# Attention with a quantized feed-forward block: where a unit's PV sums are normalized from, and how often the mask is kept

## The edit

At the third chunk of a unit VectorE now copies `pvO` and `pvD` to SBUF (`take`), and the first PV matmul of the next unit waits for the copies (`ocopy`). The reciprocal, as one instruction, and the multiply read the copies, and stand behind the later evacuations of the same slot. `tri_sb` holds each triangle once, 256 columns in place of 1,024, and the mask matmul reads it four times over a repeated axis. The first step of the `gamma` sums leaves four partial sums for each row instead of eight.

```diff
-        tri_sb = sb("tri_sb", [128, 1024], BF16)
+        tri_sb = sb("tri_sb", [128, 256], BF16)
...
+        o_sb = sb("o_sb", [128, 512], F32)
...
-                    moff = 0 if t == 0 else 512
+                    moff = 0 if t == 0 else 128
+                    tri = tri_sb[:, moff:moff + 128].unsqueeze(1).broadcast_to([128, 4, 128])
                     for par in range(2):
                         mm = tensor.matmul(out[:, par * 512:(par + 1) * 512], id_sb[:, :],
-                                           tri_sb[:, moff:moff + 512], start=False, stop=True)
+                                           tri, start=False, stop=True)
...
                 if third == 0 and u >= 1:
-                    tensor.wait_ge(sem["normd"], u)
+                    tensor.wait_ge(sem["ocopy"], u)
...
+            def take(u):
+
+                vector.wait_ge(sem["pv"], 3 * (u + 1))
+                vector.tensor_copy(o_sb[:, :], pvO[:, :])
+                vector.tensor_copy(den_sb[:, :], pvD[:, :]).then_inc(sem["ocopy"], 1)
+
             def normalize(u):
...
-                vector.wait_ge(sem["pv"], 3 * (u + 1))
-                vector.reciprocal(den_sb[:, 0:256], pvD[:, 0:256])
-                chain(vector.reciprocal(den_sb[:, 256:512], pvD[:, 256:512]))
+                vector.wait_ge(sem["ocopy"], u + 1)
+                chain(vector.reciprocal(den_sb[:, :], den_sb[:, :]))
                 vector.tensor_tensor(
                     QT_r[:, qt // 4, p * 4:(p + 1) * 4, q0:q0 + 128],
-                    pvO[:].rearrange("p (c q) -> p c q", c=4),
+                    o_sb[:].rearrange("p (c q) -> p c q", c=4),
                     den_sb[:].rearrange("p (c q) -> p c q", c=4), ALU.mult
                 ).then_inc(sem["normd"], 1)
...
-                    qred[:, (i % 32) * 8:(i % 32) * 8 + 8], qin[i % 4][:].rearrange("p (a x) -> p a x", a=8),
+                    qred[:, (i % 32) * 4:(i % 32) * 4 + 4], qin[i % 4][:].rearrange("p (a x) -> p a x", a=4),
...
                 if c % 3 == 2 and c < NCHUNK:
-                    normalize(c // 3)
+                    take(c // 3)
                 for it in FILL[c][2:]:
                     if GROUP[it][1] == "v":
                         evacuate(it)
+                if c % 3 == 2 and c < NCHUNK:
+                    normalize(c // 3)
```

More of the change, by code:

```diff
@@ L237 @@
         "qld0", "qld1", "qld2", "q2cmp", "qout0", "qout1", "xc", "xn", "xc2", "sq1", "qclip",
[1 row of a table removed]
+        "score", "tanh", "expd", "pv", "ocopy", "normd", "g", "ga", "gd",
         "w0", "w1", "w2", "w3", "w4", "w5", "xl0", "xl1",
@@ L254, in build_nc @@
     b2c = nc.dram_tensor("b2c", [128, DCH], F32, kind="ExternalInput").ap()
-    trimask = nc.dram_tensor("trimask", [128, 1024], BF16, kind="ExternalInput").ap()
+    trimask = nc.dram_tensor("trimask", [128, 256], BF16, kind="ExternalInput").ap()
     identin = nc.dram_tensor("identin", [128, 128], BF16, kind="ExternalInput").ap()
@@ L274, in build_nc @@
         ones_f32 = sb("ones_f32", [128, 128], F32)
-        qred = sb("qred", [128, 256], F32)
+        qred = sb("qred", [128, 128], F32)
         gpart = sb("gpart", [128, 32], F32)
@@ L1025, in _host_inputs @@
     m8 = np.where(u > qi, NEG, 0.0).astype(np.float32)
-    trim = np.ascontiguousarray(
-        np.concatenate([np.tile(m0, (1, 4)), np.tile(m8, (1, 4))],
-                       axis=1)).astype(ml_dtypes.bfloat16)
+    trim = np.ascontiguousarray(np.concatenate([m0, m8], axis=1)).astype(ml_dtypes.bfloat16)
     ident = np.eye(128, dtype=ml_dtypes.bfloat16)
```

## What the kernel has to compute

```python
# attention: B=4, S=4096, HID=1024, 16 query heads, 4 KV heads, D=64
q, k, v = x @ Wq.T, x @ Wk.T, x @ Wv.T          # k, v repeated for 4 heads each
scores = 30.0 * tanh((q @ k.T) * SCALE / 30.0)
mask = (j <= i) & (j > i - 1024)                # sliding causal window
p = softmax(where(mask, scores, -1e30))
x = layernorm(x + (p @ v).reshape(b, s, 1024) @ Wo.T)
# feed-forward with ternary weights: gamma = mean(abs(W))
Wq1 = clip(round(W1 / (gamma1 + 1e-5)), -1, 1)   # 4096 x 1024
Wq2 = clip(round(W2 / (gamma2 + 1e-5)), -1, 1)   # 1024 x 4096
h = relu(x @ Wq1.T + b1)
x = layernorm(x + h @ Wq2.T + b2)
```

## Where the time went without the edit

| | before |
|---|---|
| median of 3 runs | 1097.74 us (1064.48 to 1158.55) |
| the profiled execution's own time | 1061.83 us |
| its span on the slowest core | 1060.3 us |
| TensorE busy in the span | 920.6 us (87%) |
| ScalarE busy | 621.9 us (59%) |
| VectorE busy | 536.2 us (51%) |
| GpSimd busy | 375.8 us (35%) |
| chain that ended last, largest shares | TensorE 53%, VectorE 13%, DMA 12%, GpSimd 7%, issue 7%, ScalarE 6% |

### Profiler output for the unedited kernel

How to read it: one execution, slowest core, us unless ns; L and a number is a source line. 1 busy time by engine, 2 the same in 40 slices (tenths; PEclk the granted TensorE clock), 3 DMA queues, 4 the chain that set the end, 5 groups by cost and what they waited for, 6 DMA issues and landing times.

```text
span 1060.3 us, 14868 instructions; the slowest of 8 cores (1044.9 to 1060.3 us)
## 1 busy us (share of the span) xinstructions
PE 920.6 (87%) x4836; PEld 376.7 (36%) x4836; DVE 536.2 (51%) x601; ACT 621.9 (59%) x486; POOL 375.8 (35%) x352
## 2 busy tenths in 40 slices
PE   0899897897898988878789998989998999899993
PEld 0444333332333333323233333333333444344441
DVE  1257773758878566655843322427444133732225
ACT  0399896989798887758767877677661110022000
POOL 1000010777865557667720070006202504407004
PEclk9999998999999999999989999999999999999997
DMA  9939779797489859987211123311112452223312
GB/s 183 189 111 236 164 179 216 212 319 219 106 236 294 228 157 230 236 188 189 51 41 30 51 101 137 100 40 41 40 51 60 139 189 80 68 63 127 102 40 80
DMA packets 55338, 146.40 MB, mean 138 GB/s; under 512 B 6624, under 2 KB 14816, under 8 KB 53216
## 3 DMA queue, kind: packets, MB, share of 16 engines
q1 hardware_dynamic: 44064, 120.27, 38.0%
q0 software_dynamic: 11200, 25.17, 12.7%
HBM read 139.12 MB, written 18.87 MB: 149 GB/s over the span
## 4 chain that ended last, share of the span: by engine, by line
PE 53%; DVE 13%; DMA 12%; POOL 7%; issue 7%; ACT 6%; DVEq 0%; POOLq 0%; SPq 0%; ACTq 0%
PE gps L595 14%; PE gps L609 14%; PE spsP L649 5%; PE pvO L675 5%; PE pvD L681 4%; PE gps L552 4%; PE gps L564 4%; DMA w2q<-qout 3%; ACT Pst L750 3%; DMA qin<-w1P 3%; DMA tri_sb<-trimask 2%; ACT Tst L736 2%; POOL qout L445 2%; DVE den_sb L773 2%; PE spsP L657 2%
## 5 line engine op out<-in xcount | busy, mean ns | idle before, releaser
L736 ACT ACTIVATE Tst<-spsP 128x1024 f32<-128x1024 f32 x288 | 281.0, 1022 | 101.8 <-PE spsP L649 60.6
L750 ACT ACTIVATE Pst<-Tst,cm 128x3072 bf16<-128x3072 f32 x96 | 274.0, 2854 | 12.6
L609 PE MATMUL gps<-hT,ring 128*128 128x512 bf16 x1024 | 231.3, 382 | 17.6 <-DVE x2b_t L877 6.0
L595 PE MATMUL gps<-QT,ring 128*128 128x512 bf16 x1024 | 232.4, 383 | 9.3 <-DVE hT L884 5.1
L609 PEld LDWEIGHTS gps<-hT,ring 128*128 128x128 fp8e4 x1024 | 97.5, 98 | 147.7 <-issue 37.8
L595 PEld LDWEIGHTS gps<-QT,ring 128*128 128x128 fp8e4 x1024 | 97.4, 98 | 139.6 <-issue 31.7
L675 PE MATMUL pvO<-Pst,Vv 128*64 128x512 bf16 x576 | 119.1, 406 | 20.8 <-DVE QT L775 20.5
L649 PE MATMUL spsP<-QT,KT 64*128 64x512 bf16 x576 | 104.1, 394 | 37.8 <-ACT Tst L736 35.1
L884 DVE TENSOR_SCALAR hT<-gps,b_sb 128x512 bf16<-128x512 f32 x76 | 55.7, 744 | 152.8 <-PE gps L595 152.8
L681 PE MATMUL pvD<-Pst,vrep 128*64 128x512 bf16 x576 | 117.8, 400 | 0.0
L719 ACT ACTIVATE hT<-gps,b_sb 128x512 bf16<-128x512 f32 x52 | 35.6, 685 | 139.5 <-PE gps L595 139.4
(11 more groups left out here) (75 smaller groups left out, 810.7 us busy)
## 6 DMA issues: line engine op xcount, KB each, us to landing
qin<-w1P SPq DMA_DIRECT2D x32, 512.0 KB, 5.8
qin<-w2P SPq DMA_DIRECT2D x32, 512.0 KB, 8.4
qld<-w1P SPq DMA_DIRECT2D x32, 512.0 KB, 7.8
ring<-w1q SPq DMA_DIRECT2D x64, 256.0 KB, 2.6
qld<-w2P SPq DMA_DIRECT2D x32, 512.0 KB, 4.9
ring<-w2q SPq DMA_DIRECT2D x64, 256.0 KB, 2.8
ring<-wob SPq DMA_DIRECT2D x32, 256.0 KB, 6.1
xb<-xP POOLq DMA_DIRECT2D x5, 1024.0 KB, 26.5
```

Source lines behind the costliest of these rows:

```text
L595: mm = tensor.matmul(out[:, :], weight(tile, (fc % 2) * 8 + dc), QT_r[:, k, dc, :], start=(dc == 0), stop=(dc == DCH - 1))
L609: mm = tensor.matmul(out[:, :], weight(tile, fc % 16), hT[:, fc * 512:(fc + 1) * 512], start=(fc == 0), stop=(fc == NFC - 1))
L736: scalar.activation(Tst[:, (T % 3) * 1024:(T % 3 + 1) * 1024], spsP[T % 2][:, :], AF.Tanh, scale=1.0 / 240.0).then_inc(sem["tanh"], 1)
L750: scalar.activation(Pst[c % 2][:, :], Tst[:, :], AF.Exp, bias=cm30[:, :], scale=30.0).then_inc(sem["expd"], 1)
```

## Measured

The kernel now needs 1.9% more time.

The changed kernel takes 1081.86 us (median of 4 runs, 1075.95 to 1092.09). Against the kernel before the ratio is 1.0186, 95% interval 1.0145 to 1.0228: slower by some 20 us. The plain median before, now 1081.11 us over four runs, contains executions in which the chip ran slower (up to 1158.55 us), so the ratio, which leaves those out, is the number to read. The profiled execution took 1082.16 us.

A forecast was written before the change was run, and what follows sets the result against it. TensorE was taken as busiest between about 30 and 805 us, losing short waits. Gains of 16.6, 2 and at most 1 us less 6 us were netted as some 12 us off 1062 us: 1050 us, range 1034 to 1090 us.

The forecast's parts named there:

- The wait that was to go: First PV matmul of a unit waiting for VectorE's normalization of the unit before: 20.5 us in 8 waits, 16.6 us recoverable.
- The prices of the instructions: VectorE at a unit end: both copies 1.4 us, reciprocal of 512 columns 3.35 us, multiply 0.69 to 1.67 us.
- The sum of the terms: Whole kernel: gains of 16.6, 2 and at most 1 us, less a 6 us charge, given as net some 12 us.
- the added VectorE work "mostly in VectorE's idle time": VectorE at unit ends: 1.3 to 2.3 us more per unit, 42 to 72 us over 32 units, charged at 6 us.
- Evacuations behind the unit end also start some 2.8 us sooner: VectorE's evacuations after a unit end start earlier; of TensorE's 6.0 us waiting for x2 sums, 2 us counted as gain.
- The other way out: Slower, about 1087 us, if some 28 us of added VectorE work delays needed evacuations; slower by over 2%: chance 0.08.
- The mask: Smaller mask shortens the load that released the first matmul after 28.6 us; gain of 1 us at most.

## Looking back

### Why the prediction was wrong

**The outcome and its cause.** The changed kernel is 1.86% slower, where 1.1% faster was forecast (1050 us, with 1034 to 1090 us as the range). That the time lies inside the range is luck: the range was wide upward because of the spread of three earlier runs, not because of this cause. The main cause is that two PSUM copies make VectorE's work at each unit end 1.37 us longer, and that VectorE's next evacuations of TensorE's two `gps` banks stand behind it. Two runs show it from both sides. An unused VectorE instruction of 1.44 us at each unit end, with the PV banks released as before the change, took 1083.57 us, 2.03% over the kernel before; without it the same kernel took 1062.73 us. The changed kernel with its reciprocal shortened by 1.30 us, so that a unit end costs VectorE about what it did before, took 1056.12 us, 0.58% under the kernel before.

**The wait that was to go: right, but it was counted as time.** The prediction summed TensorE's waits for the PV banks and bounded the gain by 16.6 us. That wait did go, from 13.7 to 3.8 us a core (mean of eight cores; the 20.5 us it started from was the slowest core alone). With the early release and VectorE's work at its old length, the time fell by only about 6 us: waits of 11.6 us a core went at the PV banks, but 3.1 us came back as waits for `gps` banks and 3.2 us as waits for ScalarE, most of these on two cores, where a VectorE instruction was held up beside GpSimd, 9.8 us in place of 0.5 us. At most unit ends there was nothing to win: before the change a core waited for its PV banks at 6 to 8 of 32. In one unit end read instruction by instruction, where TensorE had other work, its PV matmuls start 4.35 us behind VectorE's first instruction before and after.

**The prices of the instructions: right.** Copies of 0.69 and 0.68 us, a reciprocal of 3.35 us and a multiply of 0.80 us on average were measured; 1.4 us for both copies, 3.35 us and 0.69 to 1.67 us were forecast. The sum of the terms was not right: 16.6 + 2 + 1 - 6 us is 13.6 us off, not some 12.

**The step that failed: the added VectorE work "mostly in VectorE's idle time", charged at 6 us.** The extra work alone costs some 21 us (1083.57 less 1062.73). VectorE is idle for nearly half of the span, but not behind a unit end: in the unit end that was read, it works from its first instruction on without a break to the evacuation that TensorE needs next, 5.52 us before and 6.91 us after, and TensorE's idle time ahead of the next `gps` matmul went from none to 1.42 us. Over the whole stretch with attention, TensorE's waits for VectorE at the `gps` banks grew from 18.7 to 37.6 us a core. An average busy share of 51% said nothing of that.

**"Evacuations behind the unit end also start some 2.8 us sooner": true of almost none.** The new code moves ahead of the reciprocal only evacuations from the third item of the slot on. The kernel's lists, read in the order that the source gives them, have such an evacuation of VectorE in 4 of the 32 slots in which a unit ends (slots 71, 83, 92 and 95). In the other 28 the copies are followed at once by the reciprocal, so the next evacuation is later, not sooner. The 2 us counted for this did not come: with VectorE's work at its old length the `gps` waits were 21.8 us a core, not less than the 18.7 us before. With reciprocal and multiply moved behind the first two evacuations of the next slot, `gps` waits were 20.4 us a core and the time 1068.11 us (ratio 1.0067).

**The other way out was named, with too small a chance.** The prediction gave 1087 us for the case that half of the added work stands ahead of evacuations that TensorE waits for while little of the gain at the PV banks returns. The first half of this is the mechanism that happened, at 1082 us; of the waits at the PV banks 9.9 us a core did go. The chance was 8 in 100 for slower by over 2%; the measured 1.86% (1.45 to 2.28%) lies at that border. What the forecast weighed was VectorE's idle time, and not what stands next in its queue.

**The mask: right.** The mask and the `gamma` sums alone changed nothing (ratio 1.0004), and the first matmul starts at 28.1 us in place of 28.2 us (means of eight cores), where up to 1 us was counted.

**What stays unassigned.** The start of the last exp moved by 18.9 us, TensorE's waits in the stretch by 12.7 us. The rest, some 6 us, is TensorE's own busy time there (695.4 to 701.7 us, mean of a core). Some 14 more of its matmuls fall into that stretch, and its mean granted clock over the whole execution fell from 0.969 to 0.964 of full speed; no run tells the two apart or shows why the clock fell.

### What to carry to other kernels

Copying results out early frees a PSUM bank sooner, but it adds work to the engine that copies; before doing it, read what stands behind that work in the same engine's queue, and price the delay of that, not the engine's average idle time. When work is split so that a part can wait, check from the program's own order that something useful is really moved in between. A wait that a trace shows is not yet time to be won: here 11.6 us of waits went a core, other waits grew, and the time fell by about 6 us.

### What the runs showed of the hardware

A multiply of 128x512 with one operand in PSUM took 0.69 us in all 32 units of all eight cores before, also in the 69 of these 256 that overlapped an instruction of GpSimd. With both operands in SBUF, after the change, 60 of 256 overlapped one, and 40 of them took more than 0.75 us, up to 2.09 us; of the other 216 none did. In the run that moved the reciprocal and multiply one slot later, where the multiply met GpSimd's run of eight SBUF subtractions, it took 9.97 to 10.54 us. In the profiled execution of the changed kernel a VectorE instruction with a single operand, the clamp of the variance (0.46 us in the median on the slowest core), took 9.77 and 9.78 us beside such a run on two of eight cores; it did so too on one core of the kernel with the mask and `gamma` sums alone (9.24 us), which lost no time. The six other cores of the changed kernel were slower than before without it, so it is not the cause of the loss.

The Trainium skill, page "SBUF — State Buffer", section "SBUF: two separate sides", has VectorE and GpSimd share one pair of SBUF ports under an exclusive lock for the length of an instruction, which VectorE needs in a two-port mode, or with two SBUF inputs against a GpSimd instruction that reads SBUF. The traces agree that a multiply with two SBUF inputs waits and one with a PSUM operand does not; but the multiply lasted through all eight instructions of GpSimd, 9.97 us, not through one of about 1.2 us. In which mode the clamp ran, no trace here shows.

Copying a multiply's operand from PSUM to SBUF can thus expose it to GpSimd. A matmul that reads its moving operand over a repeated axis took the same 0.389 us (median of 128) as one from a tile that held the copies.
